# A fused perceiver block in float32 on one core: inputs laid out by the host, query and key weights folded on the chip, and the tails of both token tiles in a new order

### What is the reference?

```python
def _layernorm(x, axis=-1, eps=1e-05): ...           # (x - mean) / sqrt(var + eps)

x = x + xattn(_layernorm(x), ctx_1024, Wq, bq, Wk, bk, Wv, bv)      # x 1x256x256, ctx 1x4096x256
x = x + attn(_layernorm(x), w_qkv, ln_w, w_proj)
x = x + ffn(_layernorm(x), ln_g, ln_b, attn_w, attn_b, w1, b1, w2, b2, next_w, next_b)

def xattn(q_in, k_v, ...):                           # one head of width 256
    q = q_in @ Wq + bq;  k = k_v @ Wk + bk;  v = k_v @ Wv + bv
    return softmax(q @ k.T * 256 ** -0.5) @ v

def attn(x, w_qkv, ln_w, w_proj):                    # 16 heads of width 16, groups of 64 tokens, causal
    q, k, v = split(x @ w_qkv)
    q = q * rsqrt(mean(q * q) + 1e-6) * ln_w;  k likewise      # over all 256 columns
    return (softmax(causal(q_h @ k_h.T / 4)) @ v_h) @ w_proj

def ffn(x, ...):                                     # E = 8 experts, DFF = 1024
    x_attn = (layernorm(x) * ln_g + ln_b) @ attn_w + attn_b + x
    g = x_attn.reshape(2, 8, 16, 256)                # micro batch, expert, token
    h = gelu(einsum('metd,edf->metf', g, w1) + b1)
    y = einsum('metf,efd->metd', h, w2) + b2
    return gelu(y @ next_w + next_b)
```

### What does the change do?

The host now also hands in x turned, Wq and Wk turned (Wk with its bias as one more column), five vectors in one array and five weight matrices in one array. On the chip Wq and Wk are multiplied with each other while x arrives, and x less its mean is multiplied with that product; the rows' standard deviation goes in as a rank-one term, and the scale of each row goes into the exponential. Wv and Wproj are centred along their rows (on VectorE, with the mean kept as one more column), so that the rows that the later layer norms see have no mean; the means of `attn_w` and `w_qkv` on TensorE go. The chunk loads 3 stand ahead of the weights; the splits of the chunks have another order on ScalarE and GpSimd, and GpSimd takes the low parts of the turned chunks 1 and 4 to 7. In the tail the division by the softmax sum moves behind the projection, the values are no longer shifted by an extra product, the exponential and the inner gelu are taken where the transposed result is read out of PSUM, and the order of both tiles' steps is another one on every engine. The result leaves in two stores, and the host puts its rows back in order.

```diff
...
-    DVE_LOW = 4
...
+    POOL_LOW = (1, 4, 5, 6, 7)
...
-            sp.dma_start(x_nat[:], x[0].rearrange("(t p) d -> p t d", p=P)).then_inc(ld_x, 16)
-            sp.dma_start(wk_sb, halves(xWk)).then_inc(ld_wk, 16)
-            for k in range(RAW_RING):
-                load_turned(k)
-                load_ctx(k)
-            for dst, src in ((wv_sb, xWv), (wqkv_sb, w_qkv), (wproj_sb, w_proj), (attnw_sb, attn_w),
-                             (nextw_sb, next_w)):
-                sp.dma_start(dst[:], halves(src)).then_inc(ld_rest, 16)
-            sp.dma_start(bias_row[:], row(xbv).to_broadcast([P, D])).then_inc(ld_bv, 16)
-            for dst, src in ((lnw_sb, ln_w), (lng_sb, ln_g), (lnb_sb, ln_b)):
-                sp.dma_start(dst[:], per_partition(src), allow_slow_non_contiguous=True).then_inc(ld_small, 16)
-            sp.dma_start(attnb_sb[:], attn_b.rearrange("(p c) -> p c", c=DC)).then_inc(ld_small, 16)
-            sp.dma_start(nextb_sb[:], row(next_b)).then_inc(ld_nextb, 16)
-            tiled = x[0].rearrange("(m t r) d -> m r t d", m=MICRO, t=TT)
-            for m in range(MICRO):
-                sp.dma_start(x_sb[m * MR:(m + 1) * MR], tiled[m]).then_inc(ld_xp, 16)
...
+            sp.dma_start(xT[:].rearrange("p c i -> p (c i)"), x_turned).then_inc(ld_xT, 16)
+            sp.dma_start(x_sb[:].rearrange("p t d -> p (t d)"), x_rows).then_inc(ld_x, 16)
+            for k in range(RAW_RING):
                 load_turned(k)
                 load_ctx(k)
-                if k - RAW_RING < W1_EARLY:
-                    load_w1(k - RAW_RING)
+            load_turned(3)
+            load_ctx(3)
+            sp.dma_start(wv_sb[:, :, 0:D], weights[:, 0:DC * D].rearrange("p (c n) -> p c n", c=DC)).then_inc(ld_wts, 16)
+            sp.dma_start(wproj_sb[:, :, 0:D],
+                         weights[:, DC * D:2 * DC * D].rearrange("p (c n) -> p c n", c=DC)).then_inc(ld_wts, 16)
+            at = 2 * DC * D
+            for dst, width in ((wqkv_sb, 3 * D), (attnw_sb, D), (nextw_sb, D)):
+                sp.dma_start(dst[:].rearrange("p c n -> p (c n)"), weights[:, at:at + DC * width]).then_inc(ld_wts, 16)
+                at += DC * width
+            sp.dma_start(bias_row[:], row(xbv).to_broadcast([P, D])).then_inc(ld_bv, 16)
+            sp.dma_start(nextb_sb[:], row(next_b)).then_inc(ld_nextb, 16)
+            load_turned(4)
+            load_ctx(4)
+            load_w1(0)
+            for k in range(5, NC):
+                load_turned(k)
+                load_ctx(k)
+                load_w1(k - 4)
+            load_w1(W1_EARLY)
...
+            pool.wait_ge(ld_ctx[0], 16)
+            nc.gpsimd.tensor_copy(cH[:, 0, :, 0:D], raw[:, 0]).then_inc(cH_first_ready, 1)
+            low_turned(1)
+            low_rows(0)
+            low_rows(1)
             low_rows(2)
-            pool.wait_ge(ld_bv, 16)
-            pool.wait_ge(ld_xp, 16 * MICRO)
-            for t in range(TT):
-                nc.gpsimd.tensor_tensor(xres[:, t], x_sb[:, t], bias_row[:], ALU.add).then_inc(xbv_ready, 1)
+            low_turned(4)
+            low_rows(3)
+            low_turned(5)
+            low_rows(4)
             nc.gpsimd.memset(v2[:], 0.0).then_inc(ones_ready, 1)
             pool.wait_ge(ones_ready, 1)
             for par in range(2):
                 nc.gpsimd.memset(v2[par * LS:(par + 1) * LS, :, :, :, par, HD], 1.0).then_inc(ones_ready, 1)
                 pool.wait_ge(ones_ready, 2 + par)
-            low_rows(3)
-            for k in range(DVE_LOW, NC):
-                low_turned(k)
-                low_rows(k)
...
+            pe.wait_ge(ld_xT, 16)
+            for c in range(DC):
+                last = mm(mean_bank[:, 0:TOK], mean_of[:], xT[:, c], start=(c == 0), stop=(c == DC - 1))
+            last.then_inc(mean_done, 1)
 
             pe.wait_ge(ld_wq, 16)
-            pe.wait_ge(xnT_ready, TT)
-            for e in range(DC):
-                for c in range(DC):
-                    last = mm(bank[2 + e][:, 0:TOK], wq_sb[:, c, e * P:(e + 1) * P], xnT[:, c],
-                              start=(c == 0), stop=(c == DC - 1))
-                last.then_inc(q_done, 1)
-
             pe.wait_ge(ld_wk, 16)
-            for e in range(DC):
-                for d in range(DC):
-                    last = transpose(bank[6][:, e * D + d * P:e * D + (d + 1) * P], wk_sb[:, d, e * P:(e + 1) * P])
-            last.then_inc(wkT_done, 1)
-
-            pe.wait_ge(wkT_ready, 1)
-            pe.wait_ge(q_ready, DC)
             for d in range(DC):
                 for e in range(DC):
-                    last = mm(bank[4 + d][:, 0:TOK], wkT[:, e, d * P:(d + 1) * P], xqT[:, e],
-                              start=(e == 0), stop=(e == DC - 1))
-                last.then_inc(g_done, 1)
-
-            def wait_low(k):
-                if k < DVE_LOW:
-                    pe.wait_ge(tL_first_ready, k + 1)
-                else:
-                    pe.wait_ge(tL_ready, k - DVE_LOW + 1)
+                    last = mm(wqk_bank[d][:, 0:DX], wqT[:, e, d * P:(d + 1) * P], wkT[:, e], start=(e == 0),
+                              stop=(e == DC - 1))
+                last.then_inc(wqk_done, 1)
+            pe.wait_ge(ld_vec, 16)
+            for e in range(DC):
+                last = mm(bqk_bank[0:1, 0:DX], bq_sb[:, e:e + 1], wkT[:, e], start=(e == 0), stop=(e == DC - 1))
+            last.then_inc(bqk_done, 1)
+
+            pe.wait_ge(std_ready, 1)
+            pe.wait_ge(consts, 5)
+            for t in range(TT):
+                last = mm(std_bank[0:1, t * P:(t + 1) * P], std[:, t:t + 1], ident[:], start=True, stop=True)
+            last.then_inc(std_done, 1)
+
+            for d in range(DC):
+                for c in range(DC):
+                    pe.wait_ge(wqk_ready, c + 1)
+                    pe.wait_ge(xc_ready, c + 1)
+                    mm(g_bank[d][:, 0:TOK], wqk[:, c, d * P:(d + 1) * P], xcT[:, c], start=(c == 0), stop=False)
+                pe.wait_ge(bqk_ready, 1)
+                pe.wait_ge(std_row_ready, 1)
+                mm(g_bank[d][:, 0:TOK], bqk_row[0:1, d * P:(d + 1) * P], std_row[0:1, :], start=False,
+                   stop=True).then_inc(g_done, 1)
...
+                v_cols = wqkv_sb[:, :, 2 * D:3 * D].rearrange("p c (n r e) -> p c r n e", r=2, e=HD)
+                for g in range(GT):
+                    for c in range(DC):
+                        for par in range(2):
+                            last = mm(v_bank[t][par * LS:(par + 1) * LS, g * P:(g + 1) * P],
+                                      cols[:, t, c, g * LS:(g + 1) * LS], v_cols[:, c, par], start=(c == 0),
+                                      stop=(c == DC - 1), skip_group_check=True)
...
-            for n in range(STEP_OF[NC - 1, 0] + 1):
+            for n in range(AHEAD):
                 scores(n + 2)
                 if n == 3:
                     attn_bias()
-                if n == 5:
-                    attn_mean()
-                if n == 7:
-                    qkv_mean(0, 2 * D)
-                if n == 9:
-                    qkv_mean(2 * D, 3 * D)
                 turn_p(n + 1)
                 for part in range(3):
                     weigh(n, part)
 
+            turn_p(13)
             scores(14)
             turn_an(0)
-            turn_p(13)
             weigh(12, 0)
-            xattn_out(0)
             weigh(12, 1)
             weigh(12, 2)
+            weigh(13, 0)
+            xattn_out(0)
+            turn_p(14)
+            scores(15)
             turn_x1(0)
-            scores(15)
-            project_qk(0)
-            turn_p(14)
+            weigh(13, 1)
+            weigh(13, 2)
+            weigh(14, 0)
+            weigh(14, 1)
+            project_k(0)
+            turn_p(15)
+            weigh(14, 2)
+            project_q(0)
+            weigh(15, 0)
+            weigh(15, 1)
+            weigh(15, 2)
             project_v(0)
-            weigh(13, 0)
-            weigh(13, 1)
-            shift_v(0)
-            weigh(13, 2)
-            turn_qk(0)
-            turn_p(15)
-            weigh(14, 0)
+            turn_rstd(0)
+            turn_an(1)
+            turn_k(0)
+            turn_q(0)
+            xattn_out(1)
             self_scores(0, 0)
+            turn_x1(1)
             self_scores(0, 1)
-            weigh(14, 1)
-            weigh(14, 2)
+            project_k(1)
+            turn_rstd(1)
+            project_q(1)
             turn_a(0, 0)
-            weigh(15, 0)
+            project_v(1)
             turn_a(0, 1)
-            weigh(15, 1)
             self_values(0, 0)
-            weigh(15, 2)
+            turn_k(1)
+            turn_q(1)
             self_values(0, 1)
-            turn_an(1)
-            turn_yn(0)
-            xattn_out(1)
-            project_y(0)
-            turn_x1(1)
-            turn_x2(0)
-            project_qk(1)
-            x_attn(0)
-            project_v(1)
-            turn_xa(0)
-            first(0, 0, 0)
-            shift_v(1)
```

(173 more changed lines are left out.)

605 lines of the change are left out of this document (286 added, 319 removed).

### What does the profiler show before the change?

One profiled execution on the slowest core, in us unless ns is written; L12 is line 12 of the kernel. 1 busy time (PEld: TensorE's weight loads), 2 busy tenths in 40 slices (PEclk: granted clock), 3 DMA queues, 4 the chain that ended last, 5 costly groups with the idle time before them and its releaser, 6 DMA issues.

```text
span 146.6 us, 2351 instructions
## 1 busy us (share of the span) xinstructions
PE 122.6 (84%) x873; PEld 88.7 (60%) x873; DVE 85.2 (58%) x200; ACT 56.7 (39%) x107; POOL 41.9 (29%) x44
## 2 busy tenths in 40 slices
PE   6588982899997989989999998779895699897760
PEld 2156761899995957779888967667342455434420
DVE  1562994975674798988786486464366115533121
ACT  4053926556381845256443535134016601021000
POOL 6305689860083560916001200007000002000000
PEclk9999999689999999999999999999999779999999
DMA  3999999999954000344999999993840000001001
GB/s 91 306 359 408 371 264 427 420 402 411 427 235 143 4 2 0 136 175 118 237 236 249 411 430 412 407 420 150 261 138 25 0 4 0 0 0 40 0 0 36
DMA packets 10124, 29.90 MB, mean 204 GB/s; under 512 B 1793, under 2 KB 4482, under 8 KB 9090
## 3 DMA queue, kind: packets, MB, share of 16 engines
q1 hardware_dynamic: 9778, 29.50, 56.4%
q10 hardware_dynamic: 272, 0.26, 0.5%
q0 software_dynamic: 64, 0.00, 0.5%
HBM read 29.50 MB, written 0.26 MB: 203 GB/s over the span
## 4 chain that ended last, share of the span: by engine, by line
PE 51%; SPq 11%; DVE 11%; POOL 9%; ACT 7%; issue 4%; DMA 3%; ACTq 0%; DVEq 0%
PE psum L496 9%; PE psum L411 8%; PE psum L687 6%; POOL t_hl L360 5%; PE psum L665 5%; POOL c_hl L355 5%; SPq L281 4%; PE psum L470 4%; DMA raw_turned<-in_ctx_turned 3%; PE psum L464 2%; PE psum L559 2%; PE psum L467 2%; ACT c_hl L827 2%; DVE head_max L1140 2%; DVE wide_a L1144 2%
## 5 line engine op out<-in xcount | busy, mean ns | idle before, releaser
L355 POOL TENSOR_TENSOR c_hl<-raw_ctx,c_hl 128x1024 fp32r<-128x1024 f32 x8 | 19.5, 2434 | 28.1 <-ACT c_hl L827 28.1
L348 POOL TENSOR_TENSOR root<-base,neg_half 128x1 f32<-128x1 f32 x12 | 6.6, 563 | 53.4 <-DVE base L1165 38.9
L496 PE MATMUL psum<-c_hl,pH 128*128 128x258 f32 (+1 forms) x128 | 21.0, 305 | 0.0
L496 PEld LDWEIGHTS psum<-c_hl,pH 128*128 128x128 f32 x128 | 17.5, 198 | 0.3 <-issue 0.2
L1027 DVE TENSOR_REDUCE chunk_max<-psum 128x1 f32<-128x512 f32 x16 | 11.0, 690 | 7.0 <-PE psum L470 6.9
L856 ACT ACTIVATE pH<-psum 128x512 fp32r<-128x512 f32 x16 | 9.5, 592 | 13.7 <-PE psum L411 13.7
L1037 DVE TENSOR_TENSOR pL<-psum,pH 128x512 fp32r<-128x512 f32 x16 | 11.0, 688 | 6.0 <-ACT pH L856 5.9
L846 ACT ACTIVATE p_sb<-psum,shift 128x512 f32<-128x512 f32 x16 | 10.9, 683 | 6.6 <-DVE shift L1033 4.7
L411 PE MATMUL psum<-ident,p_sb 128*128 128x128 f32 x64 | 9.8, 277 | 4.0 <-DVE pL L1037 3.3
L821 ACT ACTIVATE t_hl<-raw_turned 128x1024 fp32r<-128x1024 f32 x8 | 8.5, 1057 | 11.6 <-DMA raw_turned<-in_ctx_turned 9.2
L470 PE MATMUL psum<-t_hl,gH 128*128 128x512 f32 x32 | 10.3, 402 | 2.0 <-POOL t_hl L360 2.0
(11 more groups left out here) (151 smaller groups left out, 223.1 us busy)
## 6 DMA issues: line engine op xcount, KB each, us to landing
over_t<-in_L_ffn_w SPq DMA_DIRECT2D x5, 1024.0 KB, 17.3
over_c<-in_L_ffn_w SPq DMA_DIRECT2D x5, 1024.0 KB, 16.1
raw_turned<-in_ctx_turned SPq DMA_DIRECT2D x8, 512.0 KB, 8.9
raw_ctx<-in_ctx SPq DMA_DIRECT2D x8, 512.0 KB, 8.9
w_early<-in_L_ffn_w SPq DMA_DIRECT2D x4, 1024.0 KB, 12.1
b_sb<-in_L_ffn_b SPq DMA_DIRECT2D x2, 512.0 KB
over_raw<-in_L_ffn_w SPq DMA_DIRECT2D x1, 1024.0 KB, 19.4
over_p<-in_L_ffn_w SPq DMA_DIRECT2D x1, 1024.0 KB, 15.3
```

What stands on the lines that cost most here:

```text
L355: nc.gpsimd.tensor_tensor(cL[:, k % C_RING], raw[:, k % RAW_RING], cH[:, k % C_RING, :, 0:D].bitcast(F32), ALU.subtract).then_inc(cL_ready, 1)
L496: last = mm(A_bank[n % 2][:, 0:width], left[:, n % P_RING, b * P:(b + 1) * P], right[:, k % C_RING, b], start=(part == 0 and b == 0), stop ...
```

### What were the times without the change?

| | before |
|---|---|
| time, median of 3 runs | 149.23 us (148.66 to 149.6) |
| the profiled execution, its own time | 148.66 us |
| its span in the profile | 146.6 us |
| TensorE matmul busy | 122.6 us (84%), 873 instructions |
| VectorE busy | 85.2 us (58%), 200 |
| ScalarE busy | 56.7 us (39%), 107 |
| GpSimd busy | 41.9 us (29%), 44 |
| mean granted TensorE clock | 0.975 |
| read from HBM | 29.50 MB |

### What happened to the run time?

New time over old: 0.864, so faster.

| | before | after |
|---|---|---|
| time, median | 149.12 us (148.66 to 149.6) | 130.33 us (128.44 to 134.55) |
| ratio to before | | 0.864, 95% interval 0.857 to 0.871 |
| the profiled execution, its own time | 148.66 us | 128.44 us |
| its span | 146.6 us | 126.7 us |
| TensorE matmul busy | 122.6 us (84%) | 114.9 us (91%) |

Executions of these kernels scatter by some per cent (the changed kernel's four lie at 128.44, 129.35, 131.31 and 134.55 us), so the ratios and their intervals go by the fast executions of each kernel, and the experiments are read mostly by the length of one stage in their profile.

A forecast was written before the change was run, and what follows sets the result against it. Load order bounds the start, GpSimd's low-part subtractions and TensorE in turn the loop, dependences between small steps the tail. 149.2 - 5.5 (start) - 6.5 (loop) - 7 (tail) = 130.2 us; predicted 130, range 122 to 139.

The forecast's parts named there:

- The start: Up to the first weighted sum: ScalarE's split of the fourth turned chunk, loaded late, delays it; reordering and shorter prelude gain 5.5 us.
- The loop: Streamed steps: GpSimd's low-part subtractions asked for earlier and weight means moved off TensorE gain 6.5 of 7.2 us.
- has room: In the loop: VectorE can take over the means of the weights from TensorE; part of the loop's 6.5 us.
- The tail: From 73 us: fewer copies and interleaved attention chains gain 7 of 8.4 us idle; TensorE's work hardly shrinks, last 6.6 us stay.
- The way to the other side: GpSimd still delays scores, attention chains wait unfilled: start and loop give nothing, tail grows 3 us, to 152; slower chance 0.03.

### Why the sum came out while its terms did not

**The main cause.** The kernel is 19.9 us of span faster (146.6 to 126.7), and 12.1 of these lie in the tail, behind the first scores of step 13 (of 16, from 0; tile 0's own tail starts there), where the new order of both tiles' steps keeps TensorE fed: it is idle 4.6 us there instead of 13.4. With the old order put back on all four engines, and one load issued earlier so that the loop had no gap, the tail took 73.3 us instead of the changed kernel's 65.0, both at a granted clock of 1.00, and TensorE was idle 12.1 us; so 8.3 us belong to the order. The fastest executions say the same: 132.7 and 134.0 us with that early load and the old order, 124.5 and 125.6 us with the early load alone (whose tail in the profile was 66.4 us, at a granted clock of 0.97). The other 3.8 us of the tail (77.1 to 73.3) are what is left over: the shorter chain, less work, and a granted clock of 0.97 before. They were not taken apart under the old order. Under the new order, with the exponential and the gelu in passes of their own again, the tail was 2.8 us longer.

**The total.** 130 us were forecast, in a range of 122 to 139; 130.33 were measured. That the sum came out so close is luck: three terms made it, and their errors cancelled: start 5.5 us against 4.5, loop 6.5 against 3.35, tail 7 against 12.1.

**The start: near in size, wrong in its reason.** The forecast said that the first weighted sum stood behind ScalarE's split of the fourth turned chunk, with its late load. That step failed. With the split moved behind the first exponentials in the kernel before, the first weighted sum came 1.7 us earlier, but 1.0 us of this was there already at the first scores, ahead of the edit; the second came 0.3 us earlier, and the time was 0.996 of before (0.992 to 1.000). So the split's place cost 0.7 us: without it the exponential waits for a small operation of VectorE, held for 1.2 us beside a subtraction of GpSimd, and ScalarE then stands in the split of the next turned chunk, whose load lands at 28.4 us. In the changed kernel this load lands at 28.0, no earlier. What changed is how much is done by then: the first scores begin at 13.1 instead of 16.3 us, which is 3.2 of the 4.5 us, and the weighted sum that stands behind that landing is the third (30.8 us) and no longer the second (31.5 us). Which part of the new prelude (x and the weights turned by the host, the folded matrices, the order of the loads) brings the 3.2 us was not tried.

**The loop: the mechanism half right, the size wrong.** Between the first weighted sum and step 13 GpSimd's low parts, asked for earlier, indeed hold up no scores any more (before: three waits, 2.0 us). TensorE's work fell by 5.0 us: the products for the means left it (0.9 us for `attn_w` and 2.6 us for `w_qkv` in the chain of waits before), and about 1.5 us are the granted clock, 0.50 for the first 3.1 us of the loop before and 1.00 after, a term that the forecast did not have. The forecast counted 6.5 of 7.2 us for seven steps, as if nothing new would wait; these steps gained 3.9 us (26.1 instead of 30.0). Two new waits took 3.65 us. One, 1.7 us, was the load of the turned chunk 4 (the fifth), issued at 20 us behind the weights; with it issued by 14.5 us, TensorE had no gap in the loop, the seven steps took 23.7 us, which is 6.3 us less than before, and the time was 0.834 of before (0.824 to 0.844) instead of 0.864. The other, 2.0 us, broke the step that VectorE "has room" for the means: its two subtractions on Wv spanned 2.8 us while GpSimd ran its own of 2.4. With ScalarE doing these subtractions the gap was gone, although that run gained no time: in its profile the wait for chunk 4 was 0.8 us longer, and TensorE's granted clock was 0.58 for 2 us behind it.

**The tail: the mechanism right, the size too small.** The forecast took 7 of the 8.4 us in which TensorE idles ahead of the last 6.6 us, and let work and end stand. The 7 came out: there the idle time fell from 8.4 to 1.5 us, by 6.9. What was put at nothing made the other 5.2 us. Work fell by 3.4 (63.7 to 60.4, part of it from a granted clock of 1.00 instead of 0.97), and the end did not stay: in the last 6.6 us TensorE works 3.5 us instead of 1.65, because the last products of both tiles stand side by side.

**The way to the other side** (both tiles' attention first, with nothing to fill their waits) did not come about: TensorE is idle 4.6 us in the whole tail, so each tile's steps fill most of the other's waits. It is the old order that leaves TensorE waiting: with it put back, 6.3 of the 12.1 us of idle time lay in the last 18.5 us, where almost only one tile's feed-forward was left, and the longest single wait, 1.6 us, was for a gelu behind ScalarE's load of its table (1.28 us). The new order has the same load of the table, and no wait of TensorE behind it.

### What carries over to other kernels?

Where two chains of dependent steps share one engine, run them at the same stage side by side as far as the data allow, and leave no long chain alone at the end: such an order was worth 8 us of 130 here, more than the 2.8 us of the shorter links. A wait that is taken out of one engine's order can come back at the next load in that order, or at another engine that was nearly as late, so look at both before counting the wait as a gain. Work moved to an engine "with room" has to be checked for what it shares with its neighbour at that moment.

### What did the hardware show beyond that?

VectorE can stand for a whole operation of GpSimd. In the changed kernel two subtractions of 128x256 in SBUF spanned 2.82 us when GpSimd's subtraction (2.40 us) began with them, and 0.62 us in the run with the load of chunk 4 issued earlier, where they began between two of GpSimd's operations. The Trainium skill, page "SBUF — State Buffer", section "SBUF: two separate sides", says that the port pair that the two engines share is an exclusive lock for the whole instruction, for a VectorE operation in a two-port mode, or with two inputs in SBUF against a GpSimd operation that reads SBUF. The trace agrees with that for two inputs in SBUF (the mode of the subtractions, which have one, is in no row), and a small VectorE operation was held as long as a large one: in the kernel before an operation on 128x1 with two inputs in SBUF took 2.38 us beside GpSimd's 2.39 (0.22 us at its median, timelines of both engines), while the form with per-partition scalars that replaced it took 0.27 us in each of its 14 executions.

```profile
51.36 2.38 DVE L1033 SCALAR_TENSOR_TENSOR shift<-neg_max,qbk_sb,shift 128x1 f32<-128x1 f32 x1
```

```profile
51.33 2.39 POOL L360 TENSOR_TENSOR t_hl<-raw_turned,t_hl 128x1024 fp32r<-128x1024 f32 x1
```

Whether such operations meet differs between kernels with the same loop. In the profiled executions the loop took 39.4 us in the changed kernel, 42.8 and 43.3 us in two kernels that differ only in the tail, and 35.2 us where one load was issued earlier. Not all of this is such meetings: in the two long loops the granted clock was 0.96 instead of 1.00, and in the one of 42.8 us the load of chunk 4 landed 1.5 us later.
